# C rows by DMA, a fourth decay buffer and two spare PSUM banks in a scan stage

### Which function is being tuned?

```python
def _selective_scan(u, delta, A, B, C, D, z, delta_bias):
    delta = jax.nn.softplus(delta + delta_bias[None, :, None])
    dA = jnp.exp(jnp.einsum('bdl,dn->lbdn', delta, A))
    dBu = jnp.einsum('bdl,bnl->lbdn', delta * u, B)
    def step(h, inp):
        dA_t, dBu_t, C_t = inp
        h = dA_t * h + dBu_t
        y = jnp.einsum('bdn,bn->bd', h, C_t)
        return (h, y)
    ...
    return (y + D[:, None] * u) * _silu(z)
```

### Which lines change?

All 192 rows of C come by DMA into an SBUF ring of six, and both engines multiply by that ring; the selecting matmuls, their table and the copies that made the three bfloat16 parts are gone, and one copy per turn keeps the rows of the projection. The decays use a fourth buffer, in SBUF. The bank that held C joins `SPARE`: the rounds of the dense layers, of the projections out and of the second half of the rates take the two banks in turn, and each bank has a semaphore of its own for "has been read".

```diff
-    PRE, SPARE, PICK_C = bank[0], bank[2], bank[3]
-    DECAYS = (bank[1], bank[4], bank[5])
+    PRE, SPARES = bank[0], (bank[2], bank[3])
-    B_RING, C_RING = 6, 3
+    B_RING, C_RING, C_LATER = 6, 6, 4
+    DECAY_RING = 4
...
+    spare_rounds = {("rate", t): SLOTS * (t - 1) + rate_slot(t - 1) for t in range(1, TURNS)}
...
+        fourth = sb("s_fourth", [P, CHUNK])
+        DECAYS = (bank[1], bank[4], bank[5], fourth[:, :])
+        def spare(name):
+            return SPARES[spare_at[name] % 2]
...
                 def open_spare(name):
-                    if spare_at[name]:
-                        pe.wait_ge(spare_free, spare_at[name])
+                    if spare_at[name] >= 2:
+                        pe.wait_ge(spare_free[spare_at[name] % 2], spare_at[name] // 2)
...
-                def pick_c(s):
-                    ...
-                    if vector_steps(s):
-                        pe.wait_ge(term_vector, vector_steps(s))
-                    ...
-                    nc.tensor.matmul(PICK_C, g.pick_c[0:96, n, :], bc[:, t % 2, :],
-                                     start=True, stop=True).then_inc(c_spread, 1)
...
                 def decays(s, half):
-                    if i >= 3:
-                        act.wait_ge(scan_done, i - 2)
+                    if i >= DECAY_RING:
+                        act.wait_ge(scan_done, i - DECAY_RING + 1)
...
                 def keep_parts(t):
-                    nc.scalar.copy(rows, bc_rows(t)).then_inc(rows_kept, 1)
-                    nc.scalar.copy(bc[0:32, t % 2, :], bc_rows(t)).then_inc(hi_kept, 1)
-                    nc.scalar.copy(dt[0:rank, :], PRE[0:rank, :]).then_inc(dt_kept, 1)
+                    nc.scalar.copy(small[0:width, :], PRE[0:width, :]).then_inc(pre_free, 1)
...
                 def scan(s, half):
-                    nc.vector.tensor_tensor_scan(hh[:, s % 4, half, :], DECAYS[i % 3], dbu[:, s % D_RING, half, :], 0.0,
+                    nc.vector.tensor_tensor_scan(hh[:, s % 4, half, :], DECAYS[i % DECAY_RING], dbu[:, s % D_RING, half, :], 0.0,
                                                  ALU.mult, ALU.add).then_inc(scan_done, 1)
                 def times_c(s):
                     dve.wait_ge(scan_done, 2 * s + 2)
-                    dve.wait_ge(c_spread, vector_steps(s) + 1)
+                    c_there(dve, s)
-                    nc.vector.tensor_tensor(term[:, s % 4], hh[:, s % 4], both(PICK_C), ALU.mult).then_inc(term_vector, 1)
+                    nc.vector.tensor_tensor(term[:, s % 4], hh[:, s % 4], both(cc[:, s % C_RING, :]), ALU.mult).then_inc(term_vector, 1)
...
+                    if s >= C_LATER:
+                        c = s - C_LATER
+                        t, n = divmod(c, N)
+                        if c >= C_RING:
+                            c_used(sp, c - C_RING)
+                        sp.dma_start(cc[:, c % C_RING, :], wide[t, N + n:N + n + 1, :].broadcast_to([P, CHUNK])).then_inc(c_in[c % C_RING], 16)
```

More of the change, by code:

```diff
@@ L1719, in scans_and_dense @@
               | {("h1", m): 22 + 3 * m for m in range(HID)} | {("h2", m): 35 + 3 * m for m in range(HID)})
-    spare_rounds = {(d, name): place(d, o) for d in range(HIDDEN) for name, o in starts.items()}
+    spare_rounds = {("rate", t): SLOTS * (t - 1) + rate_slot(t - 1) for t in range(1, TURNS)}
+    spare_rounds |= {(d, name): place(d, o) for d in range(HIDDEN) for name, o in starts.items()}
     spare_rounds |= {("back", j, half): at for at, (j, half) in back_slot.items()}
     spare_at = {name: k for k, name in enumerate(sorted(spare_rounds, key=spare_rounds.get) + [("back", JOBS - 1, 0), ("back", JOBS - 1, 1)])}
[L1724 to L1727, removed]
@@ L1728, in scans_and_dense @@
+    with stage(g, InnerNorm.SEMAPHORES + " decay_ready negated through_ready taps_ready turned_over conv_ready conv_kept z_there z_kept "
+                  "parts_ready u_ready z_ready dt_kept lead_rate lead_delta delta_done du_done "
+                  "rows_stored da_ready dbu_ready scan_done first_made term_vector term_pool y_added y_kept "
+                  "pre_ready pre_free spare_ready spare_free0 spare_free1 p_squared p_rstd p_normed d_squared d_rstd d_normed gated act_done "
                   "t_centred t_squared t_var t_logged t_rstd t_normed t_gate t_gated t_up t_product t_act t_acted t_out t_resid "
@@ L1735, in scans_and_dense @@
-        b_in, c_in = sems[68:68 + B_RING], sems[68 + B_RING:]
+        (decay_ready, negated, through_ready, taps_ready, turned_over, conv_ready, conv_kept, z_there, z_kept,
+         parts_ready, u_ready, z_ready, dt_kept, lead_rate, lead_delta, delta_done, du_done,
+         rows_stored, da_ready, dbu_ready, scan_done, first_made, term_vector, term_pool, y_added, y_kept,
+         pre_ready, pre_free, spare_ready, spare_free0, spare_free1, p_squared, p_rstd, p_normed, d_squared, d_rstd, d_normed, gated, act_done,
+         t_centred, t_squared, t_var, t_logged, t_rstd, t_normed, t_gate, t_gated, t_up, t_product, t_act, t_acted, t_out, t_resid) = sems[6:59]
@@ L1736, in scans_and_dense @@
+        spare_free = (spare_free0, spare_free1)
+        b_in, c_in = sems[59:59 + B_RING], sems[59 + B_RING:]
         wide = nc.dram_tensor(f"s_wide_{g.count}", (TURNS, 32, CHUNK), F32).ap()
@@ L1777, in z_there_all, with spare_made, spare_read, read @@
                 eng.wait_ge(z_ready, j)
+        def spare(name):
+            return SPARES[spare_at[name] % 2]
+        def spare_made(eng, name):
+            eng.wait_ge(spare_ready, spare_at[name] + 1)
+        def spare_read(eng, name):
+            eng.wait_ge(spare_free[spare_at[name] % 2], spare_at[name] // 2 + 1)
+        def read(name):
+            return spare_free[spare_at[name] % 2]
+        def delta_there(eng, t):
+            if t:
+                spare_read(eng, ("rate", t))
+            else:
+                eng.wait_ge(delta_done, 1)
+        def parts_there(eng, t):
+            if t:
+                eng.wait_ge(pre_free, pre_at[("parts", t)] + 1)
+            else:
+                eng.wait_ge(dt_kept, 1)
         def b_there(eng, s):
@@ L1783, in c_there, with c_used @@
         def c_there(eng, s):
-            eng.wait_ge(c_in[pool_steps(s) % C_RING], 16 * (pool_steps(s) // C_RING + 1))
+            eng.wait_ge(c_in[s % C_RING], 16 * (s // C_RING + 1))
+        def c_used(eng, s):
+            if by_vector(s):
+                eng.wait_ge(term_vector, vector_steps(s) + 1)
+            else:
+                eng.wait_ge(term_pool, pool_steps(s) + 1)
         def turned(q, half):
@@ L1792, in both, with rows @@
             return t.unsqueeze(1).broadcast_to([P, 2, CHUNK])
-        def bc_rows(t):
-            first = 64 if t < CHUNKS else 32
-            return PRE[first:first + 32, :]
+        def rows(t):
+            return small[64:96, :] if t < CHUNKS else small[32:64, :]
         def layer(j):
@@ L1818, in rate @@
                     def rate(half):
-                        nc.tensor.matmul(RATES[half], one["dtw0"][:, half * P:(half + 1) * P], dt[0:64, :],
+                        nc.tensor.matmul(RATES[half], one["dtw0"][:, half * P:(half + 1) * P], small[0:64, :],
                                          start=True, stop=True).then_inc(lead_rate, 1)
@@ L1858, in parts, with rates @@
                     mm.then_inc(pre_ready, 1)
[L1860 to L1870, removed]
+                def rates(t):
                     w, r, rank, width = weights_of(t)
                     open_pre(("rate", t))
-                    pe.wait_ge(dt_kept, t + 1)
-                    nc.tensor.matmul(PRE, w[f"dtw{r}"][:, 0:P], dt[0:rank, :], start=True, stop=True).then_inc(pre_ready, 1)
-                    pe.wait_ge(term_vector, vector_steps(s))
-                    nc.tensor.matmul(PICK_C, w[f"dtw{r}"][:, P:2 * P], dt[0:rank, :], start=True, stop=True).then_inc(rate_ready, 1)
+                    parts_there(pe, t)
+                    nc.tensor.matmul(PRE, w[f"dtw{r}"][:, 0:P], small[0:rank, :], start=True, stop=True).then_inc(pre_ready, 1)
+                    open_spare(("rate", t))
+                    nc.tensor.matmul(spare(("rate", t)), w[f"dtw{r}"][:, P:2 * P], small[0:rank, :], start=True, stop=True).then_inc(spare_ready, 1)
                 def conv(j, half, third):
@@ L1911, in project_out @@
                     open_pre(("out", j))
-                    pe.wait_ge(spare_free, spare_at[("back", j, 1)] + 1)
+                    spare_read(pe, ("back", j, 0))
+                    spare_read(pe, ("back", j, 1))
                     for half in range(2):
@@ L1948, in chain @@
                     if t + 1 < TURNS and s == rate_slot(t):
-                        rates(t + 1, t * N + s // 2)
+                        rates(t + 1)
                     if gate_job(t) is not None and s in (19, 24):
@@ L1959, in turn_back @@
                     pe.wait_ge(y_kept, 2 * j + 2)
-                    nc.tensor.matmul(SPARE, through[:, j // CHUNKS, half, :], u[:, j % U_RING, half, :],
```

(138 more changed lines are left out.)

64 lines of the change are left out of this document (8 added, 56 removed).

### Where does the old version spend its time?

One profiled execution on the slowest core, in us unless ns is written; L12 is line 12 of the kernel. 1 busy time (PEld: TensorE's weight loads), 2 busy tenths in 40 slices (PEclk: granted clock), 3 DMA queues, 4 the chain that ended last, 5 costly groups with the idle time before them and its releaser, 6 DMA issues. The chain is left out here.

```text
span 3238.9 us, 58361 instructions
## 1 busy us (share of the span) xinstructions
PE 2954.5 (91%) x22601; PEld 1697.9 (52%) x22601; DVE 2151.4 (66%) x4823; ACT 1625.0 (50%) x3321; POOL 1076.9 (33%) x504
## 2 busy tenths in 40 slices
PE   7888899999899999998977998898889889988998
PEld 3333344444799999743434544444454344564547
DVE  6776634545777777666568887777871559936991
ACT  3545542432433333426266776776753657725762
POOL 1111100000300000000078877777850209922990
PEclk8999999999655555699988999999899999999999
DMA  5343332022000000030442222222310101250224
GB/s 156 94 111 90 89 108 84 8 78 80 16 4 4 4 4 4 2 107 1 143 142 88 77 94 86 80 82 73 98 41 41 61 1 68 99 198 0 91 98 188
DMA packets 113492, 234.32 MB, mean 72 GB/s; under 512 B 13760, under 2 KB 50752, under 8 KB 104768
## 3 DMA queue, kind: packets, MB, share of 16 engines
q1 hardware_dynamic: 113216, 230.59, 21.9%
HBM read 185.71 MB, written 44.83 MB: 71 GB/s over the span
## 5 line engine op out<-in xcount | busy, mean ns | idle before, releaser
L2547 DVE TENSOR_TENSOR_SCAN s_hh<-psum,s_dbu 128x512 f32<-128x512 f32 x384 | 447.6, 1208 | 77.3 <-ACT psum L2159 76.1
L1272 PE MATMUL psum<-h_ring,h_parts 128*128 128x4 f16 x12264 | 478.0, 168 | 3.8 <-DVE h_ring L1414 3.5
L2417 POOL TENSOR_TENSOR s_dbu<-s_du,s_bb 128x1024 f32<-128x1024 f32 x191 | 446.7, 2360 | 67.1 <-DVE s_hh L2547 56.0
L1272 PEld LDWEIGHTS psum<-h_ring,h_parts 128*128 128x128 f16 x12264 | 429.8, 106 | 51.9 <-DVE h_ring L1414 4.2
L1334 ACT ACTIVATE h_now<-psum 128x16 f32<-128x16 f32 x1024 | 187.3, 183 | 326.8 <-PE psum L1272 322.3
L2159 ACT ACTIVATE psum<-s_delta,s_decay 128x512 f32<-128x512 f32 x384 | 256.6, 686 | 109.1 <-DVE s_hh L2547 107.0
L2051 PEld LDWEIGHTS psum<-w_c,s_term 128*128 128x128 f32 x1536 | 202.3, 151 | 136.7 <-issue 117.5
L911 DVE TENSOR_TENSOR f_hid<-f_gate,psum 128x512 f32<-128x512 f32 x184 | 126.5, 687 | 205.2 <-PE psum L837 198.2
L902 POOL MEMSET r_weights<- 128x512 f32 x4 | 2.1, 524 | 777.1 <-POOLq L1224 507.3
L1414 DVE TENSOR_SCALAR h_ring<-h_now 128x16 f16<-128x16 f32 x1024 | 183.8, 179 | 115.0 <-ACT h_now L1334 11.7
L898 ACT ACTIVATE f_gate<-psum 128x512 f32<-128x512 f32 x184 | 109.6, 597 | 281.9 <-PE psum L833 281.8
(11 more groups left out here) (543 smaller groups left out, 6047.5 us busy)
## 6 DMA issues: line engine op xcount, KB each, us to landing
s_bb<-s_wide SPq DMA_DIRECT2D x192, 256.0 KB, 3.5
x_spill<-x_flip SPq DMA_DIRECT2D x28, 1024.0 KB, 3.8
f_share<-f_wide SPq DMA_DIRECT2D x208, 128.0 KB, 3.0
s_cc<-s_wide SPq DMA_DIRECT2D x60, 256.0 KB, 3.4
a_ks<-a_spread SPq DMA_DIRECT2D x96, 128.0 KB, 3.3
a_qs<-a_spread SPq DMA_DIRECT2D x96, 128.0 KB, 3.9
x_spare<-x_spill SPq DMA_DIRECT2D x4, 2048.0 KB, 7.7
x_raw<-x_spill SPq DMA_DIRECT2D x4, 2048.0 KB, 7.5
```

The costliest lines, as they stand in the source:

```text
L1272: mm = nc.tensor.matmul(here[:, cols], parts[:, part, GROUP * grp + p, :], ring[:, (i - 1) % RING, grp, cut, cols], start=False, stop=True ...
L2417: nc.gpsimd.tensor_tensor(dbu[:, s % D_RING], du[:, t % 2], both(bb[:, s % B_RING, :]), ALU.mult).then_inc(dbu_ready, 1)
L2547: nc.vector.tensor_tensor_scan(hh[:, s % 4, half, :], DECAYS[i % 3], dbu[:, s % D_RING, half, :], 0.0, ALU.mult, ALU.add).then_inc(scan_do ...
```

### How long did it take before?

| what | value |
|---|---|
| median of three runs | 3246.61 us |
| the profiled execution: its own time, its span | 3240.62 us, 3238.9 us |
| scans of the stage, first and last start | 1636.5 us, 2409.9 us |
| TensorE, VectorE, GpSimd busy in 2000 to 2100 us | 87.0, 81.0, 80.2 us |
| ScalarE busy in 2000 to 2100 us | 69.0 us |
| DMA in 2000 to 2100 us | 0.28 of 16 engines' time, 90 GB/s |

### What happened to the run time?

New time over old: 1.0282, so slower.

The changed kernel takes 3335.51 us (median of four runs, 3334.03 to 3339.47) against 3243.64 us before (median of four runs, 3236.79 to 3251.88): a ratio of 1.0282, interval 1.0264 to 1.0299. It is slower by 92 us. The profiled execution has a span of 3332.6 us.

A forecast was written before the change was run, and what follows sets the result against it. VectorE's two scans and its product with C were taken to bound the scan stage. Steps of 4.5 us plus 0.5 for the rest, times 192, gave 960 us, 186 more: 3430 us predicted, range 3285 to 3550.

The forecast's parts named there:

- the stage at 960 us: Scan stage, 192 steps, about 774 us before: 5.0 us a step predicted, 960 us, 186 us more.
- Removed waits: Scan stage, VectorE: waits ahead of products with C, 50.6 us, and perhaps half of 77.3 us for decays would go.
- VectorE's 275 us and GpSimd's 588 us can't overlap: Scan stage: VectorE's 132 products and 96 SBUF scans exclude GpSimd's operations, so 863 us at least, over 774.
- A step of 4.5 us from its order: Scan stage: VectorE-product steps about 3.6 us, 1.2 more with an SBUF scan; GpSimd-product steps 4.7 to 5.9; mean about 4.5.
- 0.5 us a step for the rest: Scan stage, each of 192 steps: 0.5 us for the rest on top of about 4.5, making 5.0 us.
- product of two SBUF operands that took 5.46 us: Scan stage before: one large VectorE product beside GpSimd, 5.46 us against 1.21 with GpSimd idle, read as mutual exclusion.

### Why was the prediction right in kind and wrong in size?

The main cause of the slowdown is the one forecast: the change gives VectorE's products with C, and every fourth scan, two SBUF operands, and such an operation and a GpSimd product each hold the other up until they end. In the trace that is 137.6 us more for the 132 products (159.2 to 296.8 us) and about 88 us more for the 96 scans (2120 ns against 1202), 225 us of VectorE's time. With GpSimd's products cut to 32 of 512 columns of each half, both kinds were back at 1.21 us and the changed kernel took 3166 us instead of 3336; the same cut took only 17 us off the kernel before. The Trainium skill, "SBUF — State Buffer", section "SBUF: two separate sides", states the rule as an exclusive lock held for the whole instruction. The trace of the changed kernel agrees: the longest product took 3.40 us, its own 1.2 and about one GpSimd product of 2.3.

The prediction set the stage at 960 us, 186 more than before, and the measured stage grew by 91 us, to 865 (first to last start of a scan). Point by point:

- *Removed waits, 50.6 us for C and perhaps half of the 77.3 us for decays (the factors that ScalarE makes for each scan).* The waits for C went fully, those for decays fell to 19.0 us, more than forecast. VectorE's waits ahead of the dense product and the gate fell by another 17 us (9.2 to 0.5 and 15.7 to 7.4). That makes 126 us; but about half of it goes with the hold. With GpSimd's products cut in both kernels, where almost nothing holds VectorE, the change removes only 62 us of the same four waits, and those for decays stay as they were (67.9 us before the change, 67.7 after).
- *VectorE's 275 us and GpSimd's 588 us can't overlap, so 863 us at least.* The stage took 865 us. The sum was nearly the answer, with some luck: it left out 38.7 us of GpSimd's smaller products, and against that operations that follow each other across the two engines overlap a little at their ends (a VectorE product of 1.2 us ended 1.1 us after the GpSimd product that held it). GpSimd was also 80% busy before, not "nearly all the time".
- *A step of 4.5 us from its order.* Measured: 864.8 / 192 = 4.50 us. This is no second confirmation, as 863 / 192 is 4.5 too. By kinds the steps did not come out as walked through: from a step's first scan to the next step's, the trace has on average 4.6 us where VectorE makes a product (5.9 with an SBUF scan) and 2.4 where it makes none (3.6), against 3.6 (4.8) and 4.7 to 5.9 predicted. Only the mean agrees; a likely reason, not tested, is that GpSimd works three steps ahead.
- *0.5 us a step for the rest, 96 us in all.* This term failed, and it is the whole difference between 960 and 865 us. The prediction named no row for it. Something beside the scans and products did exist in the kernel before: they filled 3.16 us (447.6 and 159.2 us over 192 steps) of a step of 4.03, and the rest was idle time and smaller work. But while VectorE is held, its producers work on: ScalarE waited 227 us for VectorE's scans in the changed kernel, 107 before, so its decays were ready when VectorE came to them. VectorE's busy share was 93 to 100% in every stretch of 100 us from 1700 to 2500 us, and of the old idle time almost nothing was left to add. The term measured about zero, 865 us for the stage against 863 for the sum.

The books close on VectorE: 225 us of added busy time, less 50.6 for C, 58.3 for decays and 17 for the dense product and the gate, leave 99 us; 91 were measured in the stage and 92 on the whole kernel. The remaining 8 us are slightly shorter smaller operations and a little more overlap between VectorE's own records.

The two halves of the change don't add up. C by DMA and the two banks, which no run separates, took 3254.6 us without the fourth buffer, 0.27% over the kernel before: the products' 82 us were nearly covered by the waits removed. The fourth buffer alone took 3278.7 us, 1.0% over. Together they cost 2.8%. The removed waits do nearly add up: 75 us in the first, 44 in the second, 126 in both. The time inside held operations does not: 82 us and 75 apart, 225 together, for the products took 1827 ns without the SBUF scans and 2249 with them, and these scans 1988 ns without the products' second SBUF operand and 2120 with it. Why the collisions grow wasn't tested.

### What carries over to other kernels?

Before moving an operand of VectorE from PSUM to SBUF, ask what GpSimd does at that moment: an operand in PSUM may be what lets the two run side by side. Set the sum of GpSimd's time and that of VectorE's two-operand SBUF work against the stage's time. Where the sum is the larger, as here (863 us, over 773), do not add the stage's old idle time to it, for a held engine's waits for others run out while it is held. Where it is the smaller it is only a floor: 747 us with the products alone and 704 with the SBUF scans alone, and those stages took 779 and 802. A buffer added to shorten a wait should be weighed by that wait: here 20 us of decay waits were bought alone for 75 us of longer scans, and the kernel lost 34.

### What did the runs show of the hardware?

The waiting shows as busy time, on both engines. With GpSimd's products cut to 64 columns in all, its product `s_dbu` took 610 ns on average in the changed kernel and 326 ns in the kernel before with the same cut, though nothing in it differs. The medians agree, 320 and 322 ns, and the longest in the changed kernel took 1344 ns: some were held by about one VectorE operation.

A small operation with one tensor operand suffers as well. The two 128x128 scalings of the identity (`s_through`, with one SBUF column as the factor) took 2338 ns each on average in the changed kernel, 1915 before, and 266 and 272 ns with GpSimd's products cut. The lines are of the changed kernel without and with the cut:

```profile
L2519 DVE TENSOR_SCALAR s_through<-w_c,s_skip 128x128 f32<-128x128 f32 x2 | 4.6, 2338 | 0.0
```

```profile
L2523 DVE TENSOR_SCALAR s_through<-w_c,s_skip 128x128 f32<-128x128 f32 x2 | 0.5, 266 | 0.0
```

VectorE's product of two SBUF operands that took 5.46 us in the kernel before, on which the prediction built, was not typical: it ran on past the end of the GpSimd product under way and past the whole next one, which followed without a gap, and ended 1.1 us after that. Of the products and SBUF scans in the changed kernel none took more than 3.40 us, about one GpSimd product's wait; they got their turn between two of GpSimd's. Why that one missed its turn stays open.
